# Two-layer graph kernel: start addresses in SBUF moved by 32 bytes, and the layer-2 gather adding into its tile

## What was changed

`gap0` and `gap1`, of 32 bytes each, shift the tensors behind them, so that all that TensorE reads begins at a multiple of 64 bytes. In layer 2 the gather waits for the load of `pe_t`, and adds its rows to those already in that tile; TensorE transposes that one tile, with two transposes and not four, and `xe` isn't used in layer 2.

```diff
+        sb("gap0", [P, 8])
         basis_raw = sb("basis_raw", [P, KH, B * D])
...
+        sb("gap1", [P, 8])
         xg = sb("xg", [P, XC, TG * D])
...
             def gather_rows(l, t):
-                el = e[l]
-                if t >= TE:
-                    pool.wait_ge(el["tr"], t - TE + 1)
-                pool.indirect_dma_start(out=xe[:, t % TE], out_offset=None, in_=(x if l == 0 else agg1)[:, :],
-                                        in_offset=bass.IndirectOffsetOnAxis(ap=src_i[:, t:t + 1], axis=0)
-                                        ).then_inc(el["row"][t % TE], 16)
+                if l == 0:
...
+                else:
+                    pool.wait_ge(e[1]["pe"][t % TE], 16 * (t // TE + 1))
+                    pool.indirect_dma_start(out=pe_t[:, t % TE], out_offset=None, in_=agg1[:, :],
+                                            in_offset=bass.IndirectOffsetOnAxis(ap=src_i[:, t:t + 1], axis=0),
+                                            compute_op=ALU.add).then_inc(e[1]["row"][t % TE], 16)
...
                 else:
-                    pe.wait_ge(el["pe"][s], 16 * (turn + 1))
                     pe.wait_ge(el["row"][s], 16 * (turn + 1))
-                    tiles = [pe_t[:, s], xe[:, s]]
+                    tile = pe_t[:, s]
                 after(pe, el["lo"], t)
-                for n, tile in enumerate(tiles):
-                    for i in range(KH):
-                        last = pe.matmul(psT[0][:, i * P:(i + 1) * P], tile[:, i * P:(i + 1) * P], ident[:],
-                                         start=(n == 0 and i == 0), stop=(n == len(tiles) - 1), is_transpose=True,
-                                         skip_group_check=True)
+                for i in range(KH):
+                    last = pe.matmul(psT[0][:, i * P:(i + 1) * P], tile[:, i * P:(i + 1) * P], ident[:],
+                                     start=(i == 0), stop=True, is_transpose=True, skip_group_check=True)
                 last.then_inc(el["tr"], 1)
```

More of the change, by code:

```diff
@@ L462, in gather_rows @@
             def gather_rows(l, t):
-                el = e[l]
-                if t >= TE:
-                    pool.wait_ge(el["tr"], t - TE + 1)
-                pool.indirect_dma_start(out=xe[:, t % TE], out_offset=None, in_=(x if l == 0 else agg1)[:, :],
-                                        in_offset=bass.IndirectOffsetOnAxis(ap=src_i[:, t:t + 1], axis=0)
-                                        ).then_inc(el["row"][t % TE], 16)
+                if l == 0:
+                    if t >= TE:
+                        pool.wait_ge(e[0]["tr"], t - TE + 1)
+                    pool.indirect_dma_start(out=xe[:, t % TE], out_offset=None, in_=x[:, :],
+                                            in_offset=bass.IndirectOffsetOnAxis(ap=src_i[:, t:t + 1], axis=0)
+                                            ).then_inc(e[0]["row"][t % TE], 16)
+                else:
[3 more added lines that the diff above has]
+                                            compute_op=ALU.add).then_inc(e[1]["row"][t % TE], 16)
             def gather_coefs(t):
@@ L560, in transpose_edges @@
                     pe.wait_ge(el["z"], t + 1)
-                    tiles = [xe[:, s]]
+                    tile = xe[:, s]
                 else:
-                    pe.wait_ge(el["pe"][s], 16 * (turn + 1))
                     pe.wait_ge(el["row"][s], 16 * (turn + 1))
-                    tiles = [pe_t[:, s], xe[:, s]]
+                    tile = pe_t[:, s]
                 after(pe, el["lo"], t)
-                for n, tile in enumerate(tiles):
-                    for i in range(KH):
-                        last = pe.matmul(psT[0][:, i * P:(i + 1) * P], tile[:, i * P:(i + 1) * P], ident[:],
-                                         start=(n == 0 and i == 0), stop=(n == len(tiles) - 1), is_transpose=True,
-                                         skip_group_check=True)
+                for i in range(KH):
+                    last = pe.matmul(psT[0][:, i * P:(i + 1) * P], tile[:, i * P:(i + 1) * P], ident[:],
+                                     start=(i == 0), stop=True, is_transpose=True, skip_group_check=True)
                 last.then_inc(el["tr"], 1)
```

## The program it belongs to

```python
def layer(h, basis, comp, loop_w, bias):
    hsrc, coef, msg = h[src], comp[etypes], 0
    for b in range(10):
        msg += coef[:, b:b+1] * (hsrc @ basis[b])          # 256x256 each
    return segment_sum(msg * enorm, dst, N) + bias + h @ loop_w
h0 = relu(layernorm(x))
h = relu(layer(h0, basis1, comp1, loop_w1, bias1))
h = relu(layer(h,  basis2, comp2, loop_w2, bias2))
out = x + layernorm(h + h0) * ln_g + ln_b
```

## Where the time went without the edit

| what | before |
|---|---|
| time, median of 3 | 2383.5 us (2381.74 to 2384.17) |
| profiled execution, its span | 2385.18 us, 2383.1 us |
| 1000 to 1200 us (layer 2): busy | PE 200.00, DVE 146.51, ACT 49.80, POOL 66.77 us; granted clock 1.00, DMA share 0.35 |
| 1900 to 2300 us (nodes): busy | PE 400.00, DVE 396.30, ACT 344.21, POOL 335.47 us; granted clock 1.00, DMA share 0.80 |
| PE's longest waits | 11.0 us once, L569 for the gather from `agg1`; 24.8 us in 8 waits, L620 for `loA` |
| GpSimd, one issue (median) | gather L466 979 ns; scatter that adds, L487, 1582 ns |
| landing of DMA on `agg` | 2.7 / 3.8 / 5.8 us (min, median, max) |

### Its profile

The page is one execution under the profiler, slowest core; times in us unless marked ns, Lnnn a source line. Parts: engine busy times, 40 slices in busy tenths (PEclk is TensorE's granted clock), DMA queues, the critical chain, the costliest instruction groups (busy, mean ns, idle before and its releaser), DMA issues.

```text
span 2383.1 us, 50404 instructions
## 1 busy us (share of the span) xinstructions
PE 2304.2 (97%) x13720; PEld 2020.3 (85%) x13720; DVE 1933.4 (81%) x5816; ACT 1142.2 (48%) x2664; POOL 1223.1 (51%) x999
## 2 busy tenths in 40 slices
PE   4999999999999979999999999998999999999996
PEld 3888877888888868888888888888999999999996
DVE  4777767777777767777777777777999999999997
ACT  3333333333333322222222222226888888888886
POOL 3224555444444423333333333334888888888887
PEclk9999999999999989999999999999999999999998
DMA  9996776668533333333333334335887888888883
GB/s 342 410 399 196 213 202 202 209 212 256 165 82 85 73 77 86 86 88 87 80 79 88 88 86 139 88 67 185 280 280 277 279 280 280 280 281 282 281 282 141
DMA packets 178144, 452.43 MB, mean 190 GB/s; under 512 B 23850, under 2 KB 82762, under 8 KB 178054
## 3 DMA queue, kind: packets, MB, share of 16 engines
q1 hardware_dynamic: 134470, 396.21, 47.5%
q0 software_dynamic: 40864, 52.68, 12.4%
q10 hardware_dynamic: 2720, 2.62, 0.4%
HBM read 259.02 MB, written 192.42 MB: 189 GB/s over the span
## 4 chain that ended last, share of the span: by engine, by line
PE 63%; DVE 23%; issue 9%; POOL 2%; DMA 2%; SPq 1%; DVEq 0%; ACT 0%; POOLq 0%; ACTq 0%
PE psM L620 55%; DVE cst L1146 6%; DVE dst_row L1124 5%; DVE psM L1115 5%; PE psT L594 3%; PE psT L569 3%; DVE dst_row L1131 2%; DVE psS L1157 2%; POOL agg L487 1%; PE psS L583 1%; PE psS L581 1%; DVE loA L883 1%; DVE loB L883 1%; DMA dst_row<-in_dst_dram 1%; DVE cnr L1137 1%
## 5 line engine op out<-in xcount | busy, mean ns | idle before, releaser
L986 DVE SCALAR_TENSOR_TENSOR xg<-psM,cw,xg 128x256 f32<-128x256 f32 x1568 | 684.7, 478 | 353.8 <-PE psM L620 353.4
L620 PE MATMUL psM<-basis_hi,hiA 128*128 128x512 f32 x1960 | 796.4, 406 | 24.9 <-DVE loA L883 24.8
L620 PE MATMUL psM<-basis_hi,loA 128*128 128x512 f32 x1960 | 779.0, 397 | 0.0
L620 PE MATMUL psM<-basis_lo,hiA 128*128 128x512 f32 x1960 | 775.7, 396 | 0.0
L487 POOL DMA_INDIRECT agg<-magg,sidx x156 | 248.6, 1594 | 716.8 <-ACT magg L767 482.9
L620 PEld LDWEIGHTS psM<-basis_hi,hiA 128*128 128x128 f32 x1960 | 370.6, 189 | 95.0 <-issue 23.0
L620 PEld LDWEIGHTS psM<-basis_hi,loA 128*128 128x128 f32 x1960 | 370.7, 189 | 89.2
L620 PEld LDWEIGHTS psM<-basis_lo,hiA 128*128 128x128 f32 x1960 | 372.7, 190 | 67.8
L736 ACT ACTIVATE xg<-psM,cw 128x256 f32<-128x256 f32 x392 | 164.7, 471 | 368.5 <-DVE xg L1096 226.8
L544 POOL TENSOR_TENSOR xg<-dst_row,xg 128x512 f32<-128x512 f32 x196 | 253.8, 1295 | 130.7 <-DVE dst_row L1131 130.5
L537 POOL TENSOR_TENSOR xg<-xg,b_bc 128x512 f32<-128x512 f32 x196 | 254.2, 1301 | 2.9 <-ACT dst_row L844 2.9
(11 more groups left out here) (100 smaller groups left out, 4258.4 us busy)
## 6 DMA issues: line engine op xcount, KB each, us to landing
xg<-in_x_dram SPq DMA_DIRECT2D x196, 512.0 KB, 5.5
agg<-agg_init SPq DMA_DIRECT2D x194, 512.0 KB
basis_raw<-agg SPq DMA_DIRECT2D x98, 512.0 KB, 6.5
dst_row<-agg SPq DMA_DIRECT2D x98, 512.0 KB, 4.1
out_dram<-xg SPq DMA_DIRECT2D x97, 512.0 KB, 4.8
pre_e<-xg SPq DMA_DIRECT2D x98, 128.0 KB, 3.9
xg<-pre_e SPq DMA_DIRECT2D x98, 128.0 KB, 2.8
dst_row<-in_dst_dram SPq DMA_DIRECT2D x10, 625.0 KB, 12.1
```

The lines of the kernel that those rows point to most:

```text
L620: last = pe.matmul(psM[b][:], h[:, k % 2, kh * P:(kh + 1) * P], w[:, kh, b * W2:(b + 1) * W2], start=(n == 0), stop=(n == 3 * KH - 1))
L986: dve.scalar_tensor_tensor(out=acc[:, s, j], in0=psM[b][:, j * D:(j + 1) * D], scalar=cw[:, s, n + 2:n + 3], in1=acc[:, s, j], op0=ALU.mul ...
```

## Forecast, written ahead of the run

The prediction took TensorE to bound layer 2, busy for all 200.00 us from 1000 to 1200 us. Its sum was 2383.5 - 20.6 (transposes) + 2 (first gather), about 2365 us, with a range of 2348 to 2373.

## Measured

Change in run time: -0.95%.

The changed kernel takes 2360.76 us (median; 2358.53 to 2361.89) against 2383.27 us: a ratio of 0.9905, with a 95% interval of 0.9888 to 0.9922. That is 22.5 us faster.

What follows compares the result with a forecast made beforehand.

Steps and rivals of the forecast that it cites:

- TensorE bounds layer 2: Layer 2: TensorE busy all 200.00 us from 1000 to 1200 us, VectorE 146.51, so time spared TensorE shortens the layer.
- The transposes were worth 20.6 us: Layer-2 tiles: two transposes instead of four, 0.14 us for 0.35, save 0.21 us times 98 tiles, 20.6 us.
- The slower gather hides behind a lead of over two tiles: Mid-layer 2: adding gather costs GpSimd 1582 ns, not 979; issued over two 7.5 us tiles ahead, landings 5.8 us at most.
- The feared pace set by the gather or the scatters: Layer-2 tiles: slow gather or queued scatters set the pace; half a microsecond more per tile, about 2432 us; slower: chance 0.06.
- 2 us given back at the head of the layer: Start of layer 2: only the first gather is exposed, where TensorE already waits 11.0 us; costs about 2 us.
- Alignment worth nothing: TensorE's products: aligned ones take 0.12 us each, those streaming a tensor 32 bytes off 0.117, so aligning gains nothing.

## Afterwards

### Why the prediction was right, and where it missed

The forecast was 2365 us, faster, from a saving of 20.6 us in layer 2 and 2 us given back. The kernel took 2360.76 us, a ratio of 0.9905 (0.9888 to 0.9922). The main cause is what was forecast: two transposes fewer per layer-2 tile, worth 0.21 us a tile and 20.4 us over the layer, on an engine that does not wait once the layer has started. Two terms missed, both by a few us and both to the same side: the gaps, put at nothing, took 5.2 us off layer 2, and the head of the layer gave back 1.0 us, not 2.

- **TensorE bounds layer 2: right.** With the gather changed alone, and no gaps, the kernel took 2362.17 us against 2384.85, a ratio of 0.9900 (0.9886 to 0.9914): the whole measured gain. TensorE was busy for all 700 us from 870 to 1570 us, there and in the kernels before and after.
- **The transposes were worth 20.6 us: right.** Four held TensorE for 0.35 us and two for 0.14, by the starts of the products behind them. When the changed kernel made its two transposes twice, with the adding gather and the gaps left in, a tile rose from 7.43 to 7.64 us and layer 2 from 719.21 to 739.57 us: 20.4 us came back. So neither awaiting one tile instead of two nor the DMA's part made the gain. By the medians that kernel lost 15.6 us (2376.4 against 2360.76), less than its layer 2 shows; the rest of an execution moves by several us (1633.3 and 1639.9 in two executions of the full change). The lesson in reading is that the record of one transpose lasts 273 ns, and 196 of them would have been over 53 us; spacing of starts gave the right price. The Trainium skill, "TensorE: Matmul & The Clock Gate", section "Part 4: PE-mode transpose", gives about 275 ns in one kernel's context for bf16; this trace's 273 ns for fp32 is close to it, and is a duration, not what a transpose adds to a full engine.
- **The slower gather hides behind a lead of over two tiles: right.** Its issue took 1557 ns for 979 in the median, about what the adding scatter takes, as was guessed, and its landing 4.0 us for 3.2; TensorE waited for it only once in the layer. The slowest landing took 8.1 us, and 9.3 us in the slowest of the four profiles with the adding gather. The forecast had taken 5.8 us as the most, which was so for a part of the trace; in all of layer 2 a scatter took up to 7.2 us even before. The lead, 15.8 us in a tile read in mid-layer, covers them all. GpSimd itself was still idle 3.99 us a tile. The feared pace set by the gather or the scatters did not appear. The Trainium skill, "DMA: Bandwidth & Descriptors", section "Rules for kernel authors", says that an adding DMA reads its destination and writes it later, and that one has to wait for the earlier DMA's semaphore; the gather's new wait for the load is such a wait, and no run here shows what happens without it.
- **2 us given back at the head of the layer: half of that.** TensorE's wait for the first gather was 10.98, 10.86 and 12.13 us in the three profiles with the plain gather (mean 11.3), and 13.01, 13.01, 11.89 and 11.68 us in the four with the adding one (mean 12.4): about 1.1 us, no more than the spread within either kind. The spread arises before the gather is issued: the layer's last scatter took GpSimd 1.6 to 1.8 us in four profiles and 2.5 to 2.6 us in the three with the longer waits of either kind. From the issue of the first gather to the first transposes it took 2.92 to 2.99 us with the plain gather and 3.88 to 4.01 with the adding one, so the gather itself cost 1.0 us.
- **Alignment worth nothing: wrong.** With the two gaps alone the kernel took 2378.24 us against 2384.85, a ratio of 0.9971 (0.9961 to 0.9981). A layer-2 tile fell from 7.69 to 7.64 us and layer 2 from 744.81 to 739.65, 5.2 us. The step that failed compared spacings of 0.12 and 0.117 us, read from starts given to 0.01 us, between products of different tensors. The four transposes held TensorE for 0.35 to 0.36 us in both, so the gain lies in the products: about 0.047 us over the 30 of a tile that read the basis, which the gaps move, some 1.6 ns each, and such rows can't show that; the period of a whole tile would have shown it only beside a second kernel. Layer 2's 25.6 us (744.81 less 719.21) is thus 20.4 us of transposes and 5.2 us of the gaps.
- **What stays open.** The addresses are those that the declared sizes give; no trace shows them. By them a start off a multiple of 64 bytes is not in itself the price: with both operands of every product 32 bytes off, a tile took 7.66 us and the kernel was still faster than before, at 0.9981 (0.9972 to 0.999). Before, the two operands of a layer-2 product lay differently, one on a multiple of 64 and one 32 past it; that they lie alike could be what counts, but other tensors moved as well, and this wasn't separated. Nor do the times show the gaps beside the new gather: the full change had 0.9905 and 0.9901, the gather alone 0.9900, although layer 2 is 4.2 us shorter with both (719.21 against 723.36). The rest of the same kernel took 1639.9 us in one execution and 1633.3 in another, so 4 us do not stand out in four runs of either.

### What to carry to other kernels

Where TensorE is full, let an adding DMA make a sum that TensorE makes only by a second set of transposes, provided that it is issued well ahead of its use (15.8 us here, with landings of 9.3 us at most) and the engine that issues it has idle time in each tile. Price a removed matmul by the starts of its neighbours and not by its duration. An effect of a nanosecond an instruction can't be ruled out by rows of one kernel: compare the period of a whole tile between two kernels.

### Not expected of the hardware

- Moving tensors by 32 bytes changed the pace of a full TensorE: 7.69 us a tile with one operand of the products 32 bytes past a multiple of 64 by the declared sizes, 7.66 with both, 7.64 with neither, at a granted clock of 1.00. That it is how the two lie to each other is not shown.
- An adding gather into SBUF costs GpSimd nearly what the adding scatter into DRAM does, 1562 against 1593 ns in the mean, while the plain gather takes 982.
